# The experts' last unit in an order of its own: third tile first, low-rank product in token halves, last output in other banks, last chunk stored in halves

### What does this kernel compute?

```python
def _fused_linear(x, W, qa, qb, scale, w):
    out = x @ W.T
    a = jnp.einsum('th,krh->tkr', x, qa)
    b = jnp.einsum('tkr,khr->tkh', a, qb)
    return out + scale[None, :] * jnp.einsum('tkh,tk->th', b, w)

def expert(...):                       # 8 of them; width 256, inner width 176, 8 x 8 low rank
    xe = x + w @ muW.T
    gate = jax.nn.silu(_fused_linear(xe, gW, gqa, gqb, gs, w))
    up = _fused_linear(xe, uW, uqa, uqb, us, w)
    return _fused_linear(gate * up, dW, dqa, dqb, ds, w)

y = jnp.einsum('fth,tf->th', outs, scalar).reshape(b, s, h)
...
x = _layernorm(x + _L0_ffn_ref(...), axis=-1)     # (x - mean) / sqrt(var + 1e-5)
```

### What does the change do?

The last unit (unit 7 of the last turn) no longer goes through the loop's body. TensorE makes its third tile before the other two. The low rows' low part and their move come ahead of the silu of the first tile in ScalarE's order. VectorE instead of GpSimd makes the low part of the first 128 features. `dlow` is made and cut in two halves of 256 tokens in two banks, and `y` goes to two banks that the unit before does not use. `var` and its addition of the epsilon are gone: ScalarE adds it as the bias of the square root. The last chunk's statistics, norm and store are done in two halves.

```diff
+        y_last, dlow_last = [xe_bank, low_bank], [dlow_bank, gu[0]]
...
+            for n, at in enumerate((tiles(CHUNKS - 2), *halves)):       # SyncE
+                sp.wait_ge(even_ready, n + 2)
+                sp.wait_ge(odd_ready, TT * (CHUNKS - 2) + n + 2)
+                store(at)
...
+            def last_unit():                                            # TensorE
+                n, u, slot = count(LAST, UNITS - 1), UNITS - 1, 1
+                gate_up(LAST, u, slot, False, (2,))
+                down_low(LAST, u - 1, slot)
+                gate_up(LAST, u, slot, False, (0, 1))
+                for k in range(DK):
+                    down(LAST, u - 1, k, slot, False)
...
+                pe.wait_ge(low_moved, n + 1)
+                for i in range(2):
+                    half = slice(i * CT // 2, (i + 1) * CT // 2)
+                    here = dlow_last[i][:, 0:CT // 2]
+                    pe.matmul(here, both(1), x.hi[:, CT + half.start:CT + half.stop], start=True, stop=False)
+                    if i == 0:
+                        pe.wait_ge(inner_hi, 2 * n + 2)
+                    pe.matmul(here, both(0), x.hi[:, half], start=False, stop=False)
+                    if i == 0:
+                        pe.wait_ge(inner_lo, 2 * n + 2)
+                    pe.matmul(here, both(0), x.lo[:, half], start=False, stop=True).then_inc(dlow_ready, 1)
...
+            def last_unit():                                            # ScalarE
+                n = count(LAST, UNITS - 1)
+                for i, (k, b) in enumerate(((1, 2), (0, 0))):
+                    rows, cols = FEATURES[k]
+                    act.wait_ge(gu_ready, 3 * n + 1 + i)
+                    act.activation(silu[rows, cols], gu[b][rows, :], ACT.Silu).then_inc(silu_ready, 1)
+                    if k:
+                        dlow_high(LAST, UNITS - 2)
+                    act.wait_ge(inner_ready, 2 * n + 1 + i)
+                    if k:
+                        act.wait_ge(y_ready, 2 * (n - 1))
+                    act.activation(innerT[1].hi[rows, cols], inner[rows, cols], ACT.Copy).then_inc(inner_hi, 1)
+                    if k:
+                        act.wait_ge(inner_lo, 2 * n + 1)
+                        act.activation(innerT[1].hi[0:I2, CT:2 * CT], innerT[1].lo[KR:B2, CT:2 * CT].bitcast(F32), ACT.Copy
+                                       ).then_inc(low_moved, 1)
...
+            act.wait_ge(eps_ready, 1)
+            deviation(0)
+            last_dlow_high()
+            normalise(0, range((CHUNKS - 2) * TT))
+            deviation(1)
+            normalise(1, range((CHUNKS - 2) * TT + 1, (CHUNKS - 1) * TT, 2))
+            for n in (2, 3):
+                deviation(n)
+                normalise(n, (halves[n - 2].start + 1,))
...
             turn(LAST, False, True)                                     # VectorE
-            add_output(LAST, UNITS - 2)
+            dve.memset(eps[:, :], LN_EPS).then_inc(eps_ready, 1)
+            add_output(LAST, UNITS - 3)
+            last_inner(1, gu[2][0:I2, :])
+            dlow_product(LAST, UNITS - 2)
+            dlow_low(LAST, UNITS - 2)
+            variance(CHUNKS - 3)
+            last_inner(0, gu[1][:, :])
+            n, at = count(LAST, UNITS - 1), FEATURES[0]
+            dve.wait_ge(inner_hi, 2 * n + 2)
+            dve.tensor_tensor(innerT[1].lo[at], inner[at], innerT[1].hi[at].bitcast(F32), ALU.subtract).then_inc(inner_lo, 1)
+            add_half(y_bank, UNITS - 2, 0)
+            last_dlow()
+            add_half(y_bank, UNITS - 2, 1)
             factors(0)
-            dlow_product(LAST, UNITS - 1)
-            dlow_low(LAST, UNITS - 1)
             variance(CHUNKS - 2)
-            add_output(LAST, UNITS - 1)
-            factors(1)
-            variance(CHUNKS - 1)
-            normalise(1)
-            factors(2)
-            normalise(2)
+            for i in range(2):
+                add_half(y_last, UNITS - 1, i)
+                if i == 0:
+                    factors(1)
+                moments(halves[i], TT * count(LAST, UNITS - 1) + 2 * i + 2, CHUNKS + i)
+            for t in range((CHUNKS - 2) * TT, (CHUNKS - 1) * TT, 2):
+                normalise(t)
+            for i in range(2):
+                factors(2 + i)
+                normalise(halves[i].start)
```

More of the change, by code:

```diff
@@ L1503, in experts @@
         out = a["out"].rearrange("b s d -> s b d")
-        NORM = (range(0, CHUNKS - 2), range(CHUNKS - 2, CHUNKS - 1), range(CHUNKS - 1, CHUNKS))
+        NORM = (range(0, CHUNKS - 2), range(CHUNKS - 2, CHUNKS - 1))
+        halves = [slice((CHUNKS - 1) * TT + 2 * i, (CHUNKS - 1) * TT + 2 * i + 2) for i in range(2)]
         TURNS_E = F // 2
@@ L1541, in _, with store @@
             turn(LAST, True)
[L1542 to L1548, removed]
-                             ).then_inc(stored, 16)
-            sp.wait_ge(stored, 16 * CHUNKS)
+            def store(at):
+                sp.dma_start(out[:, at, :], r[:, at.start * D:at.stop * D].rearrange("p (b d) -> p b d", b=at.stop - at.start)
+                             ).then_inc(stored, 16)
+            for c in range(CHUNKS - 2):
+                sp.wait_ge(odd_ready, TT * (c + 1))
+                store(tiles(c))
+            for n, at in enumerate((tiles(CHUNKS - 2), *halves)):
+                sp.wait_ge(even_ready, n + 2)
+                sp.wait_ge(odd_ready, TT * (CHUNKS - 2) + n + 2)
+                store(at)
+            sp.wait_ge(stored, 16 * (CHUNKS + 1))
         @block.gpsimd
@@ L1596, in _ @@
             xe_low(0, 1)
+            def last_unit():
+                n = count(LAST, UNITS - 1)
+                pool.wait_ge(inner_hi, 2 * n + 1)
+                at = FEATURES[1]
+                pool.tensor_tensor(innerT[1].lo[at], inner[at], innerT[1].hi[at].bitcast(F32), ALU.subtract
+                                   ).then_inc(inner_lo, 1)
             def turn(g, first, last):
-                for u in range(UNITS):
+                for u in range(UNITS - last):
                     for k in range(2):
@@ L1621, in _ @@
             turn(LAST, False, True)
+            last_unit()
         @block.tensor
@@ L1688, in down @@
                         mm.then_inc(y_ready, 1)
+            def last_unit():
[5 more added lines that the diff above has]
+                    down(LAST, u - 1, k, slot, False)
+                w, x = dq[slot], innerT[u % 2]
+                both = lambda k: w[:, k * 2 * KR:(k + 1) * 2 * KR]
+                pe.wait_ge(low_moved, n + 1)
[9 more added lines that the diff above has]
+                    pe.matmul(here, both(0), x.lo[:, half], start=False, stop=True).then_inc(dlow_ready, 1)
+                for k, (at, rows) in enumerate(((D1_AT, P), (D2_AT, B2))):
+                    for i in range(2):
+                        if k:
+                            pe.wait_ge(dlow_lo, n + 1 + i)
+                        for j in range(2):
+                            t = 2 * i + j
+                            mm = product(pe, y_last[i][:, j * D:(j + 1) * D],
+                                         x[0:rows, k * CT + t * P:k * CT + (t + 1) * P],
+                                         W[slot][0:rows, at:at + D], first=k == 0 and j == 0, last=k == 1,
+                                         skip_group_check=True)
+                        if k:
+                            mm.then_inc(y_ready, 1)
             def turn(g, first, last):
-                for u in range(UNITS):
+                for u in range(UNITS - last):
                     before = not (first and u == 0)
@@ L1722, in _ @@
             turn(LAST, False, True)
-            down_low(LAST, UNITS - 1, 1)
-            for k in range(DK):
-                down(LAST, UNITS - 1, k, 1, False)
+            last_unit()
         @block.scalar
@@ L1762, in _, with last_unit, last_dlow_high @@
             low_high(0, 0)
+            def last_unit():
+                n = count(LAST, UNITS - 1)
+                for i, (k, b) in enumerate(((1, 2), (0, 0))):
[5 more added lines that the diff above has]
+                    act.wait_ge(inner_ready, 2 * n + 1 + i)
+                    if k:
+                        act.wait_ge(y_ready, 2 * (n - 1))
+                    act.activation(innerT[1].hi[rows, cols], inner[rows, cols], ACT.Copy).then_inc(inner_hi, 1)
+                    if k:
+                        act.wait_ge(inner_lo, 2 * n + 1)
+                        act.activation(innerT[1].hi[0:I2, CT:2 * CT], innerT[1].lo[KR:B2, CT:2 * CT].bitcast(F32), ACT.Copy
+                                       ).then_inc(low_moved, 1)
+            def last_dlow_high():
+                n = count(LAST, UNITS - 1)
+                for i in range(2):
+                    half = slice(i * CT // 2, (i + 1) * CT // 2)
+                    act.wait_ge(dlow32_ready, n + 1 + i)
+                    act.activation(innerT[1].hi[0:KR, CT + half.start:CT + half.stop], dlow_last[i][0:KR, 0:CT // 2], ACT.Copy
+                                   ).then_inc(dlow_hi, 1)
```

(44 more changed lines are left out.)

26 lines of the change are left out of this document (14 added, 12 removed).

### What did one profiled run look like?

One profiled execution on the slowest core, in us unless ns is written; L12 is line 12 of the kernel. 1 busy time (PEld: TensorE's weight loads), 2 busy tenths in 40 slices (PEclk: granted clock), 3 DMA queues, 4 the chain that ended last, 5 costly groups with the idle time before them and its releaser, 6 DMA issues. The chain is left out here.

```text
span 938.7 us, 15902 instructions
## 1 busy us (share of the span) xinstructions
PE 876.4 (93%) x5640; PEld 788.1 (84%) x5640; DVE 626.4 (67%) x1313; ACT 536.8 (57%) x1267; POOL 352.6 (38%) x258
## 2 busy tenths in 40 slices
PE   6799999999999999899898969999999999999993
PEld 6799999999999998687677767888888888888883
DVE  5656564646465656566655555888878788788886
ACT  5655555656464737316455546676656565667554
POOL 1722222222121313030245214674757575747431
PEclk9999999999999999999999989999999999999997
DMA  6300000000000000320000021202122120200002
GB/s 237 104 1 24 1 22 0 22 0 22 0 22 0 11 1 12 111 82 1 1 1 6 7 97 35 89 23 87 31 81 73 36 93 28 87 23 23 23 1 89
DMA packets 16828, 37.71 MB, mean 40 GB/s; under 512 B 2576, under 2 KB 7312, under 8 KB 15632
## 3 DMA queue, kind: packets, MB, share of 16 engines
q1 hardware_dynamic: 16144, 35.03, 10.9%
q0 software_dynamic: 640, 2.10, 0.7%
HBM read 34.50 MB, written 2.62 MB: 40 GB/s over the span
## 5 line engine op out<-in xcount | busy, mean ns | idle before, releaser
L242 POOL TENSOR_TENSOR att_probs<-att_probs,att_share 128x512 f32<-128x512 f32 x64 | 66.3, 1039 | 193.6 <-DVE att_share L528 193.6
L432 ACT ACTIVATE att_probs<-att_score,att_bias 128x128 f32<-128x128 f32 x256 | 90.5, 381 | 41.4 <-DVE att_bias L519 41.2
L1591 POOL TENSOR_TENSOR all_xT_lo<-moe_inner,all_xT_lo 128x512 fp32r<-128x512 f32 x64 | 82.6, 1291 | 83.2 <-ACT all_xT_lo L1777 80.6
L1583 POOL TENSOR_TENSOR all_xT_hi<-moe_xe,all_xT_hi 128x1024 fp32r<-128x1024 f32 x31 | 74.5, 2403 | 64.8 <-ACT all_xT_hi L1731 63.9
L565 DVE SCALAR_TENSOR_TENSOR att_OT_lo<-att_mix,att_bv,att_OT_hi 128x512 fp32r<-128x512 f32 x64 | 45.9, 750 | 58.2 <-ACT att_OT_hi L470 58.2
L1777 ACT ACTIVATE all_xT_lo<-moe_inner 128x512 fp32r<-128x512 f32 x64 | 40.3, 630 | 76.2 <-DVE moe_inner L1848 76.1
L470 ACT ACTIVATE att_OT_hi<-att_mix,att_bv 128x512 fp32r<-128x512 f32 x64 | 43.5, 703 | 66.4 <-PE att_mix L50 66.3
L48 PE MATMUL att_proj<-att_xT_hi,att_Wq_hi 128*128 128x256 f32 x256 | 74.9, 292 | 0.5
L48 PE MATMUL att_acc<-att_Wo_hi,att_OT_hi 128*128 128x256 f32 x256 | 73.1, 286 | 1.6 <-DVE att_OT_lo L565 1.6
L50 PE MATMUL att_proj<-att_xT_hi,att_Wq_lo 128*128 128x256 f32 x256 | 72.2, 282 | 0.0
L49 PE MATMUL att_proj<-att_xT_lo,att_Wq_hi 128*128 128x256 f32 x256 | 72.2, 282 | 0.0
(11 more groups left out here) (288 smaller groups left out, 2859.6 us busy)
## 6 DMA issues: line engine op xcount, KB each, us to landing
all_stage<-in_expert_w SPq DMA_DIRECT2D x8, 1152.0 KB, 5.3
moe_spread<-soft_dram SPq DMA_DIRECT2D x64, 128.0 KB
all_scale<-in_expert_scale SPq DMA_DIRECT2D x8, 320.0 KB, 5.7
att_xT<-in_xT SPq DMA_DIRECT2D x8, 256.0 KB, 3.1
att_stage<-in_Wq SPq DMA_DIRECT2D x4, 512.0 KB, 5.0
att_stage<-in_Wo SPq DMA_DIRECT2D x4, 512.0 KB, 4.5
att_x_tok<-in_x_tok POOLq DMA_DIRECT2D x8, 256.0 KB, 3.1
out<-all_r SPq DMA_DIRECT2D x4, 512.0 KB, 3.0
```

The costliest lines, as they stand in the source:

```text
L242: pool.tensor_tensor(p3, p3, each, ALU.mult).then_inc(prob_ready, 1)
L432: ins = act.activation(p_[:, c], score[b][:, c], ACT.Exp, bias=bias[b][:, h:h + 1], scale=SCALE, accum_out=m_[:, h:h + 1])
L1583: pool.tensor_tensor(xe[u % 2].lo[:, :], xe32[:, :], xe[u % 2].hi[:, :].bitcast(F32), ALU.subtract).then_inc(xe_lo, 1)
L1591: pool.tensor_tensor(innerT[u % 2].lo[at], inner[at], innerT[u % 2].hi[at].bitcast(F32), ALU.subtract).then_inc(inner_lo, 1)
```

### What were the times without the change?

| what | value |
|---|---|
| time, median of 3 | 941.39 us (939.25 to 943.43) |
| span of the profiled execution | 938.7 us |
| PE busy | 876.4 us (93%) |
| DVE busy | 626.4 us (67%) |
| ACT busy | 536.8 us (57%) |
| POOL busy | 352.6 us (38%) |
| DMA, share of 16 engines | 10.9% in the largest queue |

### What was predicted before the run?

The last 28 us were taken as bound by a chain through VectorE and ScalarE, with PE waiting. Last norm 3.0 us later, less 0.75 for the shorter store, gave +2.2 us: 943.4 us, range 939.8 to 946.0.

### Did it help?

Change in run time: +0.29%.

The changed kernel takes 944.61 us (median of 22 runs, 942.54 to 948.27) against 942.53 us for the kernel before, run beside it (22 runs, 938.98 to 945.09). The ratio is 1.0029, with a 95% interval of 1.0019 to 1.0040: slower, by about 0.3%, or 2 to 4 us.

What follows compares the result with a forecast made beforehand.

Steps and rivals of the forecast that it cites:

- The new order: Last unit: third tile's matmuls move up several us, but engines' orders hold the gain back; low-rank product starts no earlier.
- The token halves: Last low-rank product: two half products, then four half-size steps on VectorE with ScalarE's half copies between, to about 925.8.
- The early start of the output in other banks: Last unit's output `y`: its early start lies off the chain that bounds the end; no size given.
- removed additions of the epsilon: The statistics' epsilon additions: their removal lies off the chain that bounds the end; no size given.
- Chunk 2's square root behind the eight blocks: ScalarE's queue: square root waits behind eight blocks of 4.03 us, to 931.3; VectorE waits, then has about 5.5 us left.
- The end comes a fixed time after the last norm: Tail: 4.50 us pass after the last norm before the change; a last store of half the size should save about 0.75.
- its 3.0 us: Last norm: comes at 937.2 against 934.18 before, 3.0 us later, VectorE's last norms alternating with ScalarE.

### Why was the prediction right?

It said 943.4 us with a range of 939.8 to 946.0 and a small loss of 2.2 us; the changed kernel took 944.61 us against 942.53 beside it, ratio 1.0029 (1.0019 to 1.0040), and the profiled stretch over the last unit grew by 2.07 us.

Times "into the stretch" are counted from the start of VectorE's multiplication of the last unit's low rows, an instruction ahead of everything that the change touches; the stretch runs from there to the end of the span.

The main cause: the change puts VectorE's factors for the norm of chunks 0 and 1 behind the last low-rank product and one half of unit 6's output. They come 3.2 us later; ScalarE starts the eight blocks that need them 2.1 us later (4.04 us of work), and the square root for chunk 2 stands behind them in its queue. VectorE sits idle for 1.80 us until it is done. So VectorE norms chunk 2's last block 2.09 us later (26.85 instead of 24.76 us into the stretch), chunk 2's store goes out that much later, and the last 1 MB of stores runs behind it without a gap. With those two small instructions moved up alone the stretch fell from 32.77 to 30.78 us, where the kernel before has 30.70. With the square root taken after four of the eight blocks, and nothing else changed, it fell to 30.85 us.

Point by point:

- *The new order brings the low-rank product forward by nothing.* Right. TensorE's second matmul of it starts at 923.17 us, 1.6 us of drift included, so at 921.55 on the old scale, where the kernel before started the product at 921.70. Its first matmul, which needs only the moved rows, does start 1.8 us earlier (921.54, or 919.9 on the old scale), but the second then waits 1.35 us. The first tile's silu, ready to run since TensorE finished that tile, waits on ScalarE until 921.15 us behind the third tile's copy and the rows' move. With the loop's order put back, and the rest of the change kept, the stretch was 32.45 us, 0.32 us shorter. With the silu ahead of that wait, and the first inner product ahead of chunk 1's statistics, it was 31.89 us: the idea has a gain, and the place in the two queues took it.
- *The token halves move the work behind the product forward a little.* The forecast had them end about 0.5 us early (925.8 against 926.28); they ended 0.7 us early. 0.6 of the 0.7 is that VectorE starts on the product earlier, because the factors no longer stand ahead of it (with them right behind it, which gave back the 2 us, these steps still ended 0.6 us early); from there on the halves take 2.65 instead of 2.76 us.
- *The early start of the output in other banks lies off the chain.* Right: with the old banks the stretch was 32.80 us. The forecast says the same of the removed additions of the epsilon; no run put them back, so that is not shown.
- *Chunk 2's square root behind the eight blocks makes VectorE wait.* Right: 23.05 us into the stretch for the end of the square root, against 23.3 in the forecast's rows (931.3 less 908.0). From there the forecast gave VectorE about 5.5 us of work and the last norm at 29.2 (937.2 less 908.0), which do not add up (28.8); 5.92 us were measured, to 28.97.
- *The end comes a fixed time after the last norm, and a last store of half the size saves 0.75 us of it.* The size was right for this kernel, 4.50 to 3.80 us, but that the end follows the last norm is not the whole of it. The two engines' alternation over the last two halves takes 0.70 us longer (2.12 us from chunk 2's last norm to the last of all, where it was 1.42), and the tail is 0.70 us shorter. Both lie beside the same transfer: from chunk 2's last norm to the end it is 5.94 us before and 5.92 after. The forecast counted the alternation in its 3.0 us and the shorter store in its 0.75, and so the two cancelled in its sum as well, which is luck as far as its model goes: it has no queue. In the changed kernel both limits meet within 0.1 us. The last half landed 2.3 us after its issue, where 2.2 us is the least that a half took in any trace, so the last norm held up the end as well; behind a norm that late a whole store would have ended about 0.7 us later (an estimate from the 3.0 us that the whole one took to land in the kernel before).
- The runs that show the queue: the same half stores in the kernel before gave 0.04 us, because chunk 2's 512 KB were still in transfer. With chunk 2's store left out as well, the stretch of that kernel was 0.59 us shorter. With the last chunk of the changed kernel in one piece and its store whole, the last norm came 1.76 us earlier but the end only 1.02, as chunk 2's last norm came 1.06 us earlier. In ten of eleven kernels the end stood 5.90 to 5.96 us behind chunk 2's last norm.
- For transfers between SBUF and HBM the Trainium skill ("DMA: Bandwidth & Descriptors", Where 436 GB/s comes from) gives a limit of about 358 GB/s per core; by that figure an estimate is that two stores of 512 KB take at least 2.9 us. The trace agrees: 1 MB took about 3.05 us, at about 350 GB/s.

The forecast's sum is also off by rounding: 941.39 and 2.2 are 943.6, and it says 943.4. The time was higher than forecast by 1.2 us in the median. 1.1 of these are the kernel before, which was at 941.39 in its first three runs and at 942.53 in 22; the change itself, 2.08 us in the medians, was forecast to 0.1 us.

What a better version needs follows from the same rows: chunk 2's store has to go sooner, and the last chunk's norms with it. With the factors early, the silu ahead, the first features' low part on GpSimd, the last chunk's statistics in one piece, its store in halves, and chunk 2 normed by ScalarE alone with its factors ahead of the second output half, the stretch was 28.91 us and the time 940.50 us against 941.96 (ratio 0.9978, 0.9960 to 0.9995). There chunk 2's transfer is over before the last chunk's starts.

### What carries over to other kernels?

An order that lets one engine start earlier is worth what the queues of the other engines let through: read for each operation on the chain what stands ahead of it in its own engine's queue, short scalar-like steps (factors, a square root) above all, since 0.4 us of work in the wrong place held up 4 us of norms and then a whole engine. To find what sets the end, look at whether the last transfers run without a gap. If they do, the end hangs on the operation that released the first of them, here a norm of the last chunk but one, and not only on the last operation; cutting the last piece in halves then gives nothing, as in the kernel before (0.04 us). When a tail of 30 us is tuned in a kernel of 940 us, count from an instruction just ahead of the change in each profile, because the run-to-run spread ahead of it is larger than the effect.

### What did the runs show of the hardware?

GpSimd took 1.22 us for a 128x256 block with two scalars for each partition (subtract, multiply) against 0.41 us on VectorE and 0.59 us for the like block on ScalarE, and the store that waited for its two blocks went out only when both were done (2.43 us), so the 1.22 us is real. The Trainium skill ("GPSIMD Engine Reference", Engine selection) has GpSimd about 2 times slower for operations with two inputs, which the low parts here bear out (1.29 against 0.69 us for 128x512), and near line rate with one; for this one-input form with two scalars it was 3 times slower.

From the last slice with store traffic to the end of the span it was 1.75 us with the half stores alone and also with chunk 2's store left out. With the last slice counted only as far as its GB/s fill it at 350, an estimate is 1.9 to 2.0 us in the nine traces that this was worked out for, with a last store of 512 or of 256 KB.

With nothing ahead of it in the queue a store of 512 KB landed 2.9 to 3.0 us after its issue and one of 256 KB 2.2 us after.

The spread between executions of one kernel is up to 9 us (938.07 to 947.01 in 35 runs of the kernel before), and most of it lies ahead of the change: the start of the stretch stood at 907.05 us in the profile of one of the variants and at 914.65 us in that of another, with the same work ahead of it, and the mean granted clock of the span was 0.990 and 0.979 in these two. The granted clock in 500 to 600 us was 0.97 in the first and 0.90 in the second. What makes it fall there was not tried.
